# Later issue of weights, three banks for the first projections, and an earlier third context

## The diff under test

Three things move. The loads of the later weights and of the rest of `X` are issued in the second block, beside the first layer, instead of in the first block. In each attention layer the first group's keys go to a bank of `ST` and its values to `OB`, where all three projections used `MA`; the first group's four head products, which ScalarE made, are made by VectorE. The context's staging tile `CS` is allocated once for the kernel, and the third layer's first two context groups are loaded in the experts' block.

```diff
--- before.py
+++ after.py
...
@@ -287,6 +286,8 @@
             @block.sync
             def _(sp):
                 def load(g, par, first, last):
+                    if ph == 2 and isinstance(g, int) and g < 2:
+                        return
                     if some(C0 + g - 1):
                         sp.wait_ge(s.c_transposed, C0 + g - 1)
                     sp.dma_start(CS[:, par, :, :], ctx_dram[bass.ds(g * GB, GB), :, :].rearrange(
@@ -320,14 +321,14 @@
                 pe.wait_ge(s.xt_ready, G0 + n + 1)
                 pe.matmul(MA, W[:, 0, :], XT[:, par, :], start=True, stop=True).then_inc(s.q_done, 1)
 
-            def project_k(n, par, bank_read, count):
+            def project_k(n, par, bank_read, count, bank=MA):
                 pe.wait_ge(bank_read, count)
-                pe.matmul(MA, W[:, 1, :], CT[:, par, :], start=True, stop=True).then_inc(s.k_done, 1)
-
-            def project_v(n, par, bank_read, count):
+                pe.matmul(bank, W[:, 1, :], CT[:, par, :], start=True, stop=True).then_inc(s.k_done, 1)
+
+            def project_v(n, par, bank_read, count, bank=MA):
                 pe.wait_ge(bank_read, count)
                 for b in range(GB):
-                    ins = pe.matmul(MA[:, b * P:(b + 1) * P], CT[:, par, b * P:(b + 1) * P], W[:, 2, :],
+                    ins = pe.matmul(bank[:, b * P:(b + 1) * P], CT[:, par, b * P:(b + 1) * P], W[:, 2, :],
                                     start=True, stop=True)
                 ins.then_inc(s.v_done, 1)
 
@@ -474,8 +475,8 @@
                 transpose_ctx(0, 0)
             transpose_x(0, 0)
             project_q(0, 0)
-            project_k(0, 0, s.q_ready, G0 + 1)
-            project_v(0, 0, s.k_read, G0 + 1)
+            project_k(0, 0, s.exp_done if U0 else s.xt_ready, U0 if U0 else 1, ST[:, 0, :])
+            project_v(0, 0, s.on_ready if S0 else s.xt_ready, S0 if S0 else 1, OB)
             begin_rounded(0, 0)
             for j in range(4):
                 rounded_scores(0, 0, j)
@@ -578,14 +579,14 @@
                 act.activation(qT[:, :], MA, ACT.Identity, bias=bq)
                 act.activation(qF[:, :], MA, ACT.Identity, bias=bq).then_inc(s.q_ready, 1)
 
-            def k_bias(g, par):
+            def k_bias(g, par, bank=MA):
                 act.wait_ge(s.k_done, G0 + g + 1)
                 if some(U0 + UNITS * (g - 1)):
                     act.wait_ge(s.st_done, U0 + UNITS * (g - 1))
                 if some(G0 + g):
                     act.wait_ge(s.kl_ready, G0 + g)
-                act.activation(kT[:, :], MA, ACT.Identity, bias=bk)
-                act.activation(kH[:, par, :], MA, ACT.Identity, bias=bk).then_inc(s.k_read, 1)
+                act.activation(kT[:, :], bank, ACT.Identity, bias=bk)
+                act.activation(kH[:, par, :], bank, ACT.Identity, bias=bk).then_inc(s.k_read, 1)
 
             def q_heads(g, par, heads):
                 act.wait_ge(s.q_ready, G0 + g + 1)
@@ -643,8 +644,7 @@
                 ct_copy(0, 0)
             xt_copy(0, 0)
             q_bias(0, 0)
-            q_heads(0, 0, range(4))
-            k_bias(0, 0)
+            k_bias(0, 0, ST[:, 0, :])
             q_lows(0, 0, range(4))
 
             def body(g, par, first, last):
@@ -695,11 +695,19 @@
                         dve.wait_ge(s.y_copied, g - 1)
                 short_apply(dve, s.li, LI0 + g, input_source(g), lambda b: XS[:, par, b:b + 1, :], tin)
 
-            def values(g, par):
+            def first_heads():
+                dve.wait_ge(s.q_ready, G0 + 1)
+                if U0:
+                    dve.wait_ge(s.st_done, U0)
+                for j in range(4):
+                    dve.tensor_scalar(QH[:, 0, j, :], qT[:, :], K.head[:, j:j + 1], None, ALU.mult)\
+                       .then_inc(s.qh_ready, 1)
+
+            def values(g, par, bank=MA):
                 dve.wait_ge(s.v_done, G0 + g + 1)
                 if some(S0 + GB * g):
                     dve.wait_ge(s.ve_ready, S0 + GB * g)
-                dve.tensor_tensor(V[:, :, :], MA.rearrange("p (b d) -> p b d", b=GB),
+                dve.tensor_tensor(V[:, :, :], bank.rearrange("p (b d) -> p b d", b=GB),
                                   bv.unsqueeze(1).to_broadcast([P, GB, P]), ALU.add).then_inc(s.v_ready, 1)
 
             def maximum(g, u):
@@ -779,9 +787,10 @@
 
             begin(0)
             begin(1)
+            first_heads()
             if ph == 0:
                 dve.wait_ge(s.rest, 16 * 5)
-            values(0, 0)
+            values(0, 0, OB)
             maximum(0, 0)
 
             def body(g, par, first, last):
...
@@ -1089,6 +1098,9 @@
                 for dst, src in ((W1[l % 2], D.w1_dram), (W2[:, l % 2], D.w2_dram), (B2[:, l % 2], D.b2_dram)):
                     if l or dst is not D.w1_first:
                         sp.dma_start(dst[:], src[:, l]).then_inc(s.landed[l], 16)
+            for g in range(2):
+                sp.dma_start(CS[:, g, :, :], ctx_dram[bass.ds(g * GB, GB), :, :].rearrange("b s d -> s b d"))\
+                  .then_inc(c_loaded[g], 16)
 
         def prepare(eng, l):
 
...
@@ -1798,11 +1811,6 @@
                 for dst, src in ((group(X, 0), rows_of_x[:, 0:GB, :]), (const, A.const), (cols, A.cols),
                                  (wa[:, 0], A.wa[:, 0]), (group(X, 1), rows_of_x[:, GB:2 * GB, :])):
                     sp.dma_start(dst[:], src).then_inc(early, 16)
-                for dst, src in ((rows, A.rows), (X[:, 2 * GB:, :], rows_of_x[:, 2 * GB:, :]),
-                                 (wa[:, 1:], A.wa[:, 1:]), (wf1, A.wf1), (wf2, A.wf2)):
-                    sp.dma_start(dst[:], src).then_inc(rest, 16)
-                for dst, src in small:
-                    sp.dma_start(dst[:], src).then_inc(later, 16)
 
             @block.vector
             def _(dve):
...
@@ -1821,6 +1829,15 @@
         with ExitStack() as tiles:
             T = attention_tiles(lambda name, shape, dt: tiles.enter_context(nc.sbuf_tensor(name + "_a", shape, dt)))
             with nc.Block() as block:
+                @block.sync
+                def _(sp):
+                    rows_of_x = A.x.rearrange("b s d -> s b d")
+                    for dst, src in ((rows, A.rows), (X[:, 2 * GB:, :], rows_of_x[:, 2 * GB:, :]),
+                                     (wa[:, 1:], A.wa[:, 1:]), (wf1, A.wf1), (wf2, A.wf2)):
+                        sp.dma_start(dst[:], src).then_inc(rest, 16)
+                    for dst, src in small:
+                        sp.dma_start(dst[:], src).then_inc(later, 16)
+
                 attend(block, T, 0)
                 attend(block, T, 1)
         with nc.Block() as block:
...
```

More of the change, by code:

```diff
@@ L204, in attention_tiles @@
         XT=sb("XT", [P, 2, GT], F32),
-        CS=sb("CS", [P, 2, GB, P], F32),
         CT=sb("CT", [P, 2, GT], F32),
@@ L222, in attention_tiles, with attention @@
         tin=short_norm_tiles(sb, "ti"), tout=short_norm_tiles(sb, "to"))
-def attention(nc, block, ps, s, A, ph, NG, X, Y, W, bq, bk, bv, bo, gain, shift, next_bo, ctx_dram, K, causal, ff=None):
+def attention(nc, block, ps, s, A, ph, NG, X, Y, W, bq, bk, bv, bo, gain, shift, next_bo, CS, ctx_dram, K, causal, ff=None):
     cross = ctx_dram is not None
@@ L249, in sb @@
             return ctx.enter_context(nc.sbuf_tensor(f"{name}_{ph}", shape, dt))
-        XS, XT, CS, CT, qT, kT, kH = A.XS, A.XT, A.CS, A.CT if cross else A.XT, A.qT, A.kT, A.kH
+        XS, XT, CT, qT, kT, kH = A.XS, A.XT, A.CT if cross else A.XT, A.qT, A.kT, A.kH
         QH, QL, kL, V, VE, negm, PT, OS = A.QH, A.QL, A.kL, A.V, A.VE, A.negm, A.PT, A.OS
@@ L1022, in select_tiles, with experts @@
     return t
-def experts(nc, ps, s, NG, X, Y, D, K):
+def experts(nc, ps, s, NG, X, Y, D, CS, ctx_dram, c_loaded, K):
     NL, E, FC = D.NL, D.E, D.FC
@@ L1750, in build @@
         cb = sb("cb", [P, C_ONE], BF16)
+        CS = sb("CS", [P, 2, GB, P])
         wa = sb("wa", [P, 3, 4, P])
@@ L1815, in attend @@
                       col["bk"][:, ph:ph + 1], row[f"bv{ph}"], row[f"bo{ph}"],
-                      row[f"g{ph + 1}"], row[f"s{ph + 1}"], row["bo1"], A.ctx if ph else None, K, ph == 0,
+                      row[f"g{ph + 1}"], row[f"s{ph + 1}"], row["bo1"], CS, A.ctx if ph else None, K, ph == 0,
                       Names(w1=wf1, w2=wf2, b1=col["b_ff1"], b2=row["b_ff2"], gain=row["g3"], shift=row["s3"],
@@ L1832, in build @@
                 rw=mrw[:, :, :], rb=mrb,
-            gain=mcol[:, 0:NE], shift=mcol[:, NE:2 * NE], b1=mcol[:, 2 * NE:]), K)
+            gain=mcol[:, 0:NE], shift=mcol[:, NE:2 * NE], b1=mcol[:, 2 * NE:]), CS, A.ctx, sa.c_loaded, K)
         with ExitStack() as tiles:
```

## The computation

```python
x = x + L0_xattn(layernorm(x), ctx)   # causal self-attention, cross-attention, feed-forward
x = x + L0_ffn(layernorm(x))          # 4 layers, 4 experts of 128x512x128, top 2
x = x + L1_xattn(ctx, ctx, layernorm(x))
x = x + L1_ffn(layernorm(x))          # 8 experts of width 64, top 2, and a shared one

def attention(q_in, kv_in):           # 16 heads of 8
    q, k, v = q_in @ Wq + bq, kv_in @ Wk + bk, kv_in @ Wv + bv
    return softmax(q @ k.T / sqrt(8)) @ v @ Wo + bo
```

## Where the time went without the edit

| | us |
|---|---|
| median of three runs | 1785.79 (1781.16 to 1785.9) |
| profiled execution | 1782.78 |
| its span | 1781.0 |
| TensorE busy | 1634.9 (92%) |
| VectorE busy | 974.7 (55%) |
| ScalarE busy | 897.2 (50%) |
| GpSimd busy | 677.3 (38%) |
| mean granted TensorE clock | 0.957 |

### One profiled run, no edit

One profiled execution on the slowest core, in us unless ns is written; L12 is line 12 of the kernel. 1 busy time (PEld: TensorE's weight loads), 2 busy tenths in 40 slices (PEclk: granted clock), 3 DMA queues, 4 the chain that ended last, 5 costly groups with the idle time before them and its releaser, 6 DMA issues. The chain is left out here.

```text
span 1781.0 us, 42746 instructions
## 1 busy us (share of the span) xinstructions
PE 1634.9 (92%) x16282; PEld 1345.7 (76%) x16282; DVE 974.7 (55%) x3352; ACT 897.2 (50%) x1370; POOL 677.3 (38%) x847
## 2 busy tenths in 40 slices
PE   4999979999759999999999999999999899995878
PEld 2776756666538988899999999999999756664666
DVE  2675635666756656445344354454454256666675
ACT  3776747767314343443444434444444377772543
POOL 2343333445344643445433544434535323221000
PEclk9998979999869999999999999999999889997899
DMA  4000000000020000010000100000000000000000
GB/s 160 3 3 3 3 13 14 8 8 2 1 83 1 2 1 0 1 54 1 1 0 1 54 1 1 1 1 1 1 1 0 19 13 14 7 1 1 12 13 24
DMA packets 18711, 23.57 MB, mean 13 GB/s; under 512 B 1648, under 2 KB 15472, under 8 KB 17520
## 3 DMA queue, kind: packets, MB, share of 16 engines
q1 hardware_dynamic: 18544, 21.28, 3.6%
HBM read 19.18 MB, written 2.10 MB: 12 GB/s over the span
## 5 line engine op out<-in xcount | busy, mean ns | idle before, releaser
L1225 ACT ACTIVATE moe_HT<-ps,moe_B 128x512 f32<-128x512 f32 x512 | 340.7, 692 | 369.2 <-PE ps L1142 368.6
L1155 PEld LDWEIGHTS ps<-moe_W,moe_HT 128*128 128x128 f32 x4096 | 476.5, 192 | 16.8 <-DVE moe_ACC L1320 7.4
L1155 PE MATMUL ps<-moe_W,moe_HT 128*128 128x128 f32 x4096 | 478.1, 275 | 5.3 <-DVE moe_ACC L1320 5.3
L1320 DVE SCALAR_TENSOR_TENSOR moe_ACC<-ps,moe_G,moe_ACC 128x128 f32<-128x128 f32 x384 | 108.0, 344 | 330.3 <-POOL moe_ACC L1401 201.2
L1140 PE MATMUL ps<-moe_XH,moe_WH 128*128 128x512 f32 x512 | 215.1, 420 | 0.0
L1391 POOL TENSOR_TENSOR moe_ACC<-Y,moe_SG 128x512 f32<-128x512 f32 x32 | 33.3, 1041 | 459.2 <-DVE moe_SG L1308 446.9
L1141 PE MATMUL ps<-moe_XH,moe_WL 128*128 128x512 f32 x512 | 203.4, 397 | 0.0
L1142 PE MATMUL ps<-moe_XL,moe_WH 128*128 128x512 f32 x512 | 202.6, 396 | 0.0
L710 DVE TENSOR_REDUCE negm_a<-ps 128x8 bf16<-128x1024 f32 x128 | 156.3, 1221 | 57.8 <-PE ps L365 54.5
L1401 POOL TENSOR_TENSOR moe_ACC<-moe_ACC,moe_TB 128x512 f32<-128x512 f32 x128 | 163.6, 1278 | 15.2 <-POOL moe_TB L1397 10.1
L626 ACT ACTIVATE PT_a<-ps 128x1024 f32<-128x1024 f32 x128 | 130.9, 1023 | 71.9 <-PE ps L407 68.7
(11 more groups left out here) (287 smaller groups left out, 3036.4 us busy)
## 6 DMA issues: line engine op xcount, KB each, us to landing
moe_W<-mw_d SPq DMA_DIRECT2D x6, 1024.0 KB, 5.8
w_first<-mw_d SPq DMA_DIRECT2D x2, 1024.0 KB, 6.1
CS_a<-ctx_d SPq DMA_DIRECT2D x8, 256.0 KB, 2.8
CS_b<-ctx_d SPq DMA_DIRECT2D x8, 256.0 KB, 2.7
out_d<-last_O SPq DMA_DIRECT2D x8, 256.0 KB, 2.2
moe_B<-mb_d SPq DMA_DIRECT2D x4, 256.0 KB, 7.1
rows<-rows_d SPq DMA_DIRECT2D x1, 896.0 KB, 6.7
const<-const_d SPq DMA_DIRECT2D x1, 670.0 KB, 4.0
```

The costliest lines, as they stand in the source:

```text
L1155: ins = pe.matmul(YB[:, e % 2, b * P:(b + 1) * P], HT[:, e % 2, c, b * P:(b + 1) * P], W2[:, l % 2, e, c, :], start=c == 0, stop=c == FC - 1)
L1225: act.activation(HT[:, e % 2, c, :], HB[:, c, :], ACT.Gelu, bias=B1[:, j:j + 1])\
L1320: ins = dve.scalar_tensor_tensor(out=seq(Y, g, b) if e == E - 1 else ACC[:, par, b:b + 1, :], in0=YB[:, e % 2, b * P:(b + 1) * P].unsqueez ...
```

## On the chip

Run time went down by 0.96%.

The median fell from 1784.78 us (1781.16 to 1785.9) to 1766.58 us (1765.87 to 1767.6), 18.2 us less, both medians of four executions: a ratio of 0.9904, 95% interval 0.9888 to 0.992, which is 14 to 20 us. The profiled execution's span fell from 1781.0 us to 1765.7 us, 15.3 us. The profiled execution of the kernel after was the slowest of its four (1767.6 us), so the spans show less than the medians.

What follows compares the result with a forecast made beforehand. Nothing saturated: the serial starts of three attention layers, each engine waiting for the one before, were taken to bound the affected time. Terms 9.0 - 1.0 + 9.0 + 0.7 = 17.7 us sooner; predicted 1768.5 us, range 1763 to 1776.

Steps and rivals of the forecast that it cites:

- The main cause: First layer's opening: with the later loads issued in the second block, first statistics start near 8.5 us, 9.0 us sooner.
- The 1 us: First layer's first values: 1 us taken back because the later loads would arrive at 20 to 23 us, values at 20.5 us.
- the banks' term: Starts of three attention layers: three banks remove ScalarE waits of 1.36 and 1.66 us, 3.0 us per layer, 9.0 us.
- 9.7 us were forecast: Starts of the attention layers: 9.0 us from the banks together with 0.7 us from the third context's earlier load.
- The context's term: Third layer's start: the context no longer lands 2.8 us into the layer; the normalised input limits the gain to 0.7 us.
- strongest way to a slower kernel: Granted clock stays at its lower level some 25 us longer somewhere, giving about 1793 us; slower was given 0.02.
- the opening's: First layer's start: VectorE no longer waits for SyncE to issue every load; forecast 9.0 us sooner.

## Review

### Why the prediction was right

The prediction was 1768.5 us with a range of 1763 to 1776 us, and the kernel took 1766.58 us. The direction, the size of the whole and the main cause were right. One term was sized wrongly, a cost beside it was not foreseen, and that the sum still came out is in part luck.

**The main cause is the order of issue.** The first block ended only when SyncE had issued every load, at about 17.1 us, and all engines waited for that though their own data were there: VectorE's first statistics came at 17.53 us after 9.48 us of idleness. With the later loads issued in the next block they came at 8.09 us. The prediction forecast a gain of 9.0 us by this, and it was 9.4 us. With the loads' move alone, the kernel took 1774.72 us in place of 1782.9 us, a ratio of 0.9952 (0.9936 to 0.9968), and reached its first maximum 9.3 us sooner. (VectorE takes one maximum for each unit of 8 heads, so the first marks the end of a layer's serial start and the fourth three units more.) That is 8.2 us, about half of the whole.

**The loads that come later cost nothing.** The prediction took 1 us back, as it expected them at 20 to 23 us and the first values at 20.5 us. With the head products back on ScalarE the loads were there at 21.14 us, within that estimate. But the maximum behind the values waited for TensorE's rounded scores, and these waited for the head products. The 1 us should have been 0. It would come due once the products are quick: with GpSimd held back until they were done, VectorE's first values waited 2.53 us for the last of these loads, until 21.59 us.

**The step that failed is the size of the head products, and with it of the banks' term.** The prediction had VectorE's four head products (the first group's queries times one column per head) at 0.69 us each, 2.8 us, beside 4.2 us of the two projections for keys and values, and so gave each layer the full 3.0 us of the two removed waits. They took 3.79 us and became the last thing that the first scores wait for: TensorE stood for 2.93 us in the first layer and 2.96 us in the third. The wait is that long also because the projections, now back to back, ran in part at the higher clock level and took 2.5 us in the first layer (15.62 to 18.08 us) in place of 4.2 us. Up to its first maximum a layer gained 1.9, 2.4 and 2.6 us, the last with the context's share, 6.9 us where 9.7 us were forecast. The products are short in themselves, 0.48 us each with GpSimd held back until they were done; the first two took 1.59 and 1.49 us while GpSimd subtracted at the same time, and the last two 0.47 us. The Trainium skill, in "SBUF — State Buffer", section "Who interferes with whom", says that VectorE's `tensor_scalar` can use a port pair that it shares with GpSimd, and that one of the two then blocks for the other's whole instruction. The trace agrees in the size: 0.47 us alone and 1.59 us beside a GpSimd instruction of 1.27 us. It does not agree in who waits: by that section the one that issues first keeps the pair, but VectorE's product is recorded as starting at 17.17 us, ahead of GpSimd's at 17.21 us, and it was the product that became longer, while GpSimd's took 1.26 us alone. Putting the four products back on ScalarE left the first scores where they were within 0.05 us and the kernel at 1767.68 us, so of the second part of the change only the banks count. The banks, the products and the earlier context together, with the later loads put back, took 1777.38 us against 1782.9 us, a ratio of 0.996 (0.9943 to 0.9978): 5.5 us where 9.7 us were forecast.

**The context's term was right.** It was to give 0.7 us: the third layer's input transposes started 4.64 us after its first statistics before and 3.96 us after. No run moved the context alone, so this is read from the two traces.

**The clock was seen as a risk in the wrong place.** The prediction named a longer stretch at the lower level somewhere as its strongest way to a slower kernel, with 25 us. That price was too high by itself: the same eight matmuls took 1.03 us at the lower level and 0.62 us at the higher, so 25 us at the lower level would cost about 10 us (an estimate from these two). The stretch came in small, from the change itself: the projections, now back to back, end in a gap of 2 to 3 us, after which the granted clock was 0.50 from 21 to about 34 us in the first layer though TensorE was busy nearly all that time. The kernel before came off the lower level 20 to 23 us after its first statistics, the kernel after 26 us after them. Three units later the first layer's lead had gone from 11.4 to 8.6 us and the second's from 13.1 to 11.0 us. With extra matmuls on TensorE in that gap, whose result nobody reads, the clock stayed at 1.00 in the first layer and its fourth maximum came 4.2 us sooner after the layer's start. This fits the Trainium skill, "TensorE: Matmul & The Clock Gate", section "What's actually happening", by which the gate follows how busy the array has been recently. Why the kernel with the loads put back in the first block, behind a gap of 2.67 us, was at the higher level again after about 7 us in place of about 13 us, no run shows. The effect on the median stayed within the spread of executions: 1767.12 us with the extra matmuls.

**How the terms add up, and what was luck.** The loads' move alone and the rest alone have the ratios 0.9952 and 0.996, which multiply to 0.9912, inside the interval of the whole (0.9888 to 0.992), so within the spread nothing is missing between the parts. The two traces differ by 15.3 us, of which 9.4 us are the opening's. What each layer's start kept is read at its fourth maximum, three units past the gap. The start of a layer to its fourth maximum, in us:

| | first layer | second | third |
|---|---|---|---|
| before | 25.52 | 23.48 | 26.25 |
| after | 26.40 | 23.19 | 23.53 |
| with the later loads put back | 23.60 | 20.98 | 25.98 |

So the starts kept 2.1 us in the traced execution of the kernel after (0.9 us lost, 0.3 and 2.7 us gained) and 4.7 us in that with the loads put back (1.9, 2.5 and 0.3 us). That leaves 3.8 us of the 15.3 us. 2.2 us of them lie between the first layer's fourth maximum and the second layer's start, where no instruction changed. Both kernels pause there once, TensorE for 3.0 us before and for 4.0 us after; by stretches around that pause, first the kernel before and then the kernel after:

```profile
...
134.00:138.00 4.00, 1.87 (x41) 1.45 (x41) 0.82 (x1) 0.17 (x1) 0.00 (x0) 0.98 0.02 4
138.00:148.00 10.00, 9.38 (x90) 6.26 (x93) 4.24 (x16) 3.46 (x5) 3.51 (x6) 0.50 0.01 2
148.00:152.00 4.00, 3.98 (x64) 2.58 (x64) 1.77 (x3) 3.54 (x7) 2.65 (x4) 0.99 0.01 4
...
```

```profile
...
125.00:128.00 3.00, 0.00 (x0) 0.00 (x0) 0.00 (x0) 0.44 (x1) 0.00 (x0) 0.66 0.00 0
128.00:133.00 5.00, 4.64 (x59) 3.89 (x60) 1.25 (x2) 0.72 (x2) 0.59 (x2) 0.52 0.01 3
133.00:136.00 3.00, 3.00 (x60) 2.16 (x58) 2.76 (x12) 1.48 (x3) 0.00 (x0) 1.00 0.02 5
...
```

The kernel before was then held at 0.50 for the 10 us from 138 us on, while TensorE was busy; the kernel after had TensorE busy at about that level only from 128 to 133 us. No run isolates that, and the same kernel's executions differ by as much, 1781.16 to 1785.9 us before. That the forecast of 17.7 us came so near to the 18.2 us between the medians is in part luck: the starts kept about a fifth to a half of the 9.7 us forecast for them, these 3.8 us were in no term, and against 1782.9 us, the median of thirteen other executions of the kernel before, the change is worth 16.3 us. The forecast time is also 0.4 us off its own sum: 17.7 us from 1785.79 us leave 1768.1 us, not 1768.5 us.

### What to carry to other kernels

A block that ends at a barrier lasts as long as its slowest issuer: look what SyncE still issues when the other engines have been done, and move that behind the barrier. Where waits are taken off a serial start, list what the next consumer needs and time each of them, since the gain ends at the second-latest; and give an operation moved to VectorE the time that it takes beside what GpSimd does at that moment. A gap on TensorE costs more than itself where the clock falls after it, so a start is judged some units later, not at its first result.

### What the runs showed of the hardware

- A VectorE product of 128x512 float32 by a column took 0.48 us alone and 1.49 to 1.59 us beside GpSimd's subtraction, which took 1.27 and 1.31 us beside it and 1.26 us alone.
- After a gap of 2 to 3 us on TensorE, with the same work behind it, the lower clock level lasted for very different times: about 13 us in the first layer of the kernel after and about 7 us with the later loads put back, and three units took 11.97 and 9.16 us. What sets that was not found.
- The issue of one load on SyncE took 6.58 us before, 4.80 us after, in place of the 0.43 us of the small loads around it, directly behind the load of 24 sequences. No run shows why.
- In the kernel before the granted clock is recorded as 1.00 for the first 38 us, while the same eight matmuls took 1.03 us at 37.18 us and 0.62 us at 40.69 us. The durations, not the column, tell the level there.
